# Products of an identity into an idle half bank, between the steps of a recurrence

**Trace summary.** One profiled execution on the slowest core, in us unless ns is written; L12 is line 12 of the kernel. 1 busy time (PEld: TensorE's weight loads), 2 busy tenths in 40 slices (PEclk: granted clock), 3 DMA queues, 4 the chain that ended last, 5 costly groups with the idle time before them and its releaser, 6 DMA issues.

```text
span 516.9 us, 12976 instructions
## 1 busy us (share of the span) xinstructions
PE 468.8 (91%) x4434; PEld 331.0 (64%) x4434; DVE 318.2 (62%) x1197; ACT 264.9 (51%) x881; POOL 33.7 (7%) x108
## 2 busy tenths in 40 slices
PE   4799898799998899998989989998998998999985
PEld 3587686568776677876767766566654564555652
DVE  6766777657767767776766755776337836116631
ACT  3353645423655566545434446743467358774462
POOL 7310101200000201000000000000000000000000
PEclk9899999569999999996985979995599999999997
DMA  8500000000000000000000000000001001001001
GB/s 304 196 0 2 2 0 3 3 0 1 3 0 2 1 2 2 1 1 1 2 0 3 1 1 1 3 2 2 3 1 22 3 2 22 3 4 22 3 3 22
DMA packets 7983, 8.38 MB, mean 16 GB/s; under 512 B 5616, under 2 KB 6896, under 8 KB 7792
## 3 DMA queue, kind: packets, MB, share of 16 engines
q1 hardware_dynamic: 7488, 7.29, 4.4%
q10 hardware_dynamic: 432, 0.27, 0.2%
HBM read 6.44 MB, written 1.05 MB: 14 GB/s over the span
## 4 chain that ended last, share of the span: by engine, by line
PE 76%; ACT 11%; DVE 6%; issue 3%; DMA 2%; POOL 1%; ACTq 0%; SPq 0%; DVEq 0%
PE ybk L971 17%; PE hid L1116 14%; PE cbk L1133 11%; PE ybk L1092 6%; DVE vbk L1438 3%; PE hid L1068 2%; PE hid L1021 2%; ACT hb L819 2%; ACT d L893 2%; PE hid L957 2%; PE hid L1024 2%; ACT hs L897 2%; PE cbk L1068 1%; PE hid L1003 1%; PE hid L996 1%
## 5 line engine op out<-in xcount | busy, mean ns | idle before, releaser
L1133 PEld LDWEIGHTS cbk<-hs,rec 128*128 128x128 f32 x512 | 87.1, 211 | 61.3 <-ACT hs L897 45.1
L1133 PE MATMUL cbk<-hs,rec 128*128 128x8 f32 x512 | 97.6, 263 | 18.7 <-ACT hs L897 16.6
L1116 PE MATMUL hid<-xsp,up 128*128 128x256 f16 x672 | 99.7, 292 | 2.6 <-ACT hb L819 0.9
L1438 DVE TENSOR_TENSOR_SCAN vbk<-d 128x16 f32<-128x16 f32 x256 | 51.2, 200 | 80.4 <-ACT d L893 76.9
L971 PE MATMUL ybk<-hg,down 128*128 128x256 f32 x352 | 100.2, 412 | 0.0
L893 ACT ACTIVATE d<-cbk 128x8 f32<-128x8 f32 x256 | 45.4, 177 | 91.7 <-PE cbk L1133 91.1
L897 ACT ACTIVATE hs<-vbk 128x8 f32<-128x8 f32 x256 | 45.3, 177 | 63.7 <-DVE vbk L1438 62.1
L1116 PEld LDWEIGHTS hid<-xsp,up 128*128 128x128 f16 x672 | 66.7, 110 | 15.7 <-ACT hb L819 3.0
L971 PEld LDWEIGHTS ybk<-hg,down 128*128 128x128 f32 x352 | 63.1, 199 | 6.8 <-DVE hg L1320 0.7
L1433 DVE SCALAR_TENSOR_TENSOR d<-hs,leak,d 128x8 f32<-128x8 f32 x256 | 56.9, 222 | 13.4 <-ACT hs L897 12.9
L1320 DVE TENSOR_TENSOR hg<-hb,hid 128x512 f32<-128x512 f32 x64 | 43.7, 687 | 3.8 <-PE hid L957 3.7
(11 more groups left out here) (192 smaller groups left out, 613.3 us busy)
## 6 DMA issues: line engine op xcount, KB each, us to landing
qz<-up_in SPq DMA_DIRECT2D x3, 512.0 KB, 7.6
kp<-maskr_in SPq DMA_DIRECT2D x1, 1024.0 KB, 12.4
out_dram<-silu SPq DMA_DIRECT2D x4, 256.0 KB, 2.9
x<-x_in SPq DMA_DIRECT2D x7, 128.0 KB, 9.3
down<-down_in SPq DMA_DIRECT2D x1, 768.0 KB, 9.8
att<-att_in SPq DMA_DIRECT2D x1, 751.0 KB, 10.5
down<-down_in SPq DMA_DIRECT2D x1, 640.0 KB, 6.7
qz<-rows SPq DMA_DIRECT2D x32, 2.0 KB, 1.7
```

Source lines behind the costliest of these rows:

```text
L1116: m = pe.matmul(into, up[:, pw, a:a + P], x_part(c, l, px, slice(0, n)), start=j == 0, stop=j == 2)
L1133: pe.matmul(cbk[c % 2][:, o:o + B], wh, hs[:, t, :], start=False, stop=True, skip_group_check=True).then_inc(gate_pre, 1)
L1438: nc.vector.tensor_tensor_scan(vps, d0[:, t % ZR].rearrange("p b o -> p (b o)"), d1[:, t % 2].rearrange("p b o -> p (b o)"), 0.0, ALU.mult ...
```

**Timings so far.**

| | us |
|---|---|
| median of 3 runs | 521.86 |
| lowest, highest | 519.17, 523.8 |
| the profiled execution's own time | 518.71 |
| its span, first to last instruction | 516.9 |
| TensorE busy | 468.8 (91% of the span) |
| VectorE, ScalarE busy | 318.2 (62%), 264.9 (51%) |
| mean granted clock of TensorE | 0.915 |

**Computes.**

```
x = x + MoE_0(x, cond)      # shared expert (silu), router over 8 experts, top 2, gelu experts
x = x + MoE_1(x, cond)      # the same with two shared experts
x = x + scan(x)             # per step: gate = sigmoid(h Wh' + z Wz' + b); h = tanh(h (1 - alpha) + gate z)
x = x + attention(x)        # 16 heads of 8, causal, one image key and value in front, softmax, projection
```

**Modification.** Three edits. First, a function `warming` goes through TensorE's order and works out for each step, from the planned costs, how many products of 0.107 us lift the work in the gap behind it to 0.62 us; MT counts as nothing; the gap behind the last step gets none. Second, so many products of a 128x128 fp16 identity by itself, repeated to 256 columns, are issued right behind the STEP and ahead of the gap's units, with no wait and no semaphore, into columns 256 to 511 of the `cbk` bank that the chunk does not use. Nothing reads them. One such product with start=True stands ahead of the order. Third, as cbk[0] takes these products in the last chunk, it opens to units only after the last step (255) and no more from step 224 on.

```diff
+DENSE = .62
...
-    open_at = {NHT: ("NEW", T - 1), NHT + 1: ("NEW", STARTS[-1]), NHT + 2: ("NEW", T - 1)}
+    open_at = {NHT: ("NEW", T - 1), NHT + 1: ("NEW", T - 1), NHT + 2: ("NEW", T - 1)}
...
+def warming(order):
+    at = [i for i, (key, _) in enumerate(order) if key[0] == "STEP"]
+    out = {}
+    for i, j in zip(at, at[1:]):
+        work = sum(costs(key)["pe"][0] for key, _ in order[i + 1:j] if key[0] != "MT")
+        out[order[i][0][1]] = max(0, round((DENSE - work) / .107))
+    return out
...
                 if bank_of[key] >= NHT:
-                    pe.wait_ge(h_full, STARTS[-1] + 1 if bank_of[key] == NHT + 1 else T)
+                    pe.wait_ge(h_full, T)
...
+            repeats = warming(lists["pe"])
+            same = id16[:].rearrange("p (o n) -> p o n", o=1).broadcast_to([P, 2, P])
+            pe.matmul(cbk[1][:, 256:512], id16[:], same, start=True, stop=True, skip_group_check=True)
             for key, _ in lists["pe"]:
                 if key[0] == "STEP":
...
                     pe.matmul(cbk[c % 2][:, o:o + B], wh, hs[:, t, :], start=False, stop=True,
                               skip_group_check=True).then_inc(gate_pre, 1)
+                    for i in range(repeats.get(t, 0)):
+                        pe.matmul(cbk[(c + 1) % 2][:, 256:512], id16[:], same, start=False, stop=True,
+                                  skip_group_check=True)
```

**After the run.** Faster: a run takes 4.4% less time than it did.

The changed kernel takes 498.61 us (median of 10 runs, 496.04 to 499.08) where the kernel before, run beside it, takes 521.33 (10 runs, 517.35 to 525.61): a ratio of 0.9563 [0.9528, 0.9597]. The prediction was 503.0, with a range of 494 to 513. The profiled execution took 500.08 us, its span is 498.3 and its mean granted clock 0.990 (before: 518.71, 516.9 and 0.915). Ratios, and the 32 runs of the kernel before that are used further on, leave out the slow runs, over 1.5% above the fastest of their kernel.

What follows compares the result with a forecast made beforehand. Steps bound by latency across three engines at full clock, slowed where TensorE's clock halves. Gains of 15.0 us (stretches) and 2.8 (tail) less 1.5 (bank) make 16.3: 518.71 to 502.4 profiled, said as 503, range 494 to 513.

Steps and rivals of the forecast that it cites:

- Rival 1: All gaps: clock doesn't stay up, repeats only lengthen slow gaps; 534 us; chance 0.06 with other losses above 524.
- The stretches: Five half-clock stretches of the recurrence, 46 steps: at full clock 72.33 us become 52.6, 19.7 saved, 15.0 after exceptions.
- MT: Six MT gaps with 6 repeats each: next step's product about 0.3 us late, -1.8 us in all.
- Consumers in line: VectorE and ScalarE operations ahead of the next SCAN or GATE, delayed by repeats: -0.6 us (0 to -4).
- GT after step 44: TensorE's wait for GpSimd's routing before GT: about 1.2 us lies open, -1.2 us (0 to -2).
- The bank: Last chunk: cbk0 closed to units until step 255, some units move to the tail, -1.5 us (+1 to -5).
- the tail: Attention after the recurrence: 6.88 us at half clock there run at full, gain 2.8 us (0 to 3.4).
- If that spread is from falls of the clock: Runs of the kernel before: if so, runs after stand at 502.4 us, if from elsewhere at 505; 503 was said.
- 2: Full A gaps get no repeat; clock still falls ahead of 268 and 347; about 512 us; chance 0.17 with 3.
- 3: Clock stays, but padding delays the chain 0.2 us in each of 59 gaps; 512 us; chance 0.17 with 2.
- 4: Lost bank: all seven units go into the tail, whose order worsens; 507 us; within the forecast's 0.60.
- 5: Everything hides and each step goes at 1.10; 493.6 us, or 496 with MT's price; chance 0.11.

Runs made afterwards that it cites:

- e1: The changed kernel with its bank edit but no repeat issued; 525.8 us, ratio 1.0109 to the kernel before.
- e2: The changed kernel with each repeat of 256 columns replaced by three products of 8 columns; 523.1 us, ratio 0.9971 to the kernel before.
- e11: The changed kernel with each repeat replaced by five products of 8 columns; one run, 528.47 us beside 520.61 for the kernel before.
- e5: The changed kernel with thirteen more repeats after step 44, ahead of GT; 500.64 us, ratio 0.9631 to the kernel before.
- e6: The changed kernel with MT's planned cost counted as work in quarter 1 only (1 repeat there, not 6); 497.48 us, ratio 0.9569 to the kernel before.
- e3: The changed kernel with repeats only in chunks 0 to 6 and the bank as before the change; 507.21 us, ratio 0.9721 to the kernel before.
- e10: The changed kernel with the same repeats issued behind the gap's units, right ahead of the next STEP; 498.26 us, ratio 0.9555 to the kernel before.
- e4: The changed kernel with MT's planned 0.55 us counted as work everywhere (one repeat, not six); 500.57 us, ratio 0.9595 to the kernel before.
- e9: The changed kernel with the edits of e5 and e6 together; 496.89 us (6 runs), ratio 0.9516 to the kernel before.

**Why the prediction was right, and where it was off.**

**The mechanism held.** The clock fell because the gaps lacked large products. With them it stays and the steps go at about 1.10 to 1.2; without them (e1), or with small ones (e2, e11), it falls. Rival 1 is gone. What the prediction read ahead of a fall was looser than it says, though: its stretch from 299.30 holds two whole gaps without a product and then the start of six products of 256 columns, and each A ahead of the fall at 268 has one of 512 columns (both rows are of before).

```profile
301.93 1.00 PE L1116 MATMUL hid<-xsp,up 128*128 128x256 f16 x6
```

```profile
266.29 0.38 PE L1021 MATMUL hid<-mb,twice 128*128 128x512 bf16 x1 [0.17 <-issue]
```

Large products were not absent there; more of them, in the gaps that lacked them, hold the clock, and how many are enough was not measured. The Trainium skill's advice (TensorE: Matmul & The Clock Gate, Why this matters for your kernels) is to leave no long idle gaps between bursts of products. In e11 there was hardly any idle time by the profile, 3.36 of 3.40 us being busy, and the clock fell at the end: for this kernel the measurement decides, and what the gaps are filled with counts.

**The stretches.** 19.7 less the exceptions, 15.0, measured 15.8. That it came so near is in part luck: the 15.8 hold a fall of 1.9 us that was not forecast, made good because the other exceptions in these stretches came to 19.7 - 15.8 - 1.9 = 2.0 us and not to the 4.7 summed. Two of the MT gaps (after steps 177 and 239) and the four late consumers lie outside them. MT: 0.275 us late each, 6 x 0.275 = 1.65, where 1.8 was said. Consumers in line: steps 93 and 100 +0.12 each, 15 and 170 +0.07 each, 0.4 where 0.6 was said. Heavy gaps (after steps 159, 253 and 254): 1.72, 1.25 and 1.35 us from NEW to NEW, 0.9 above three steps at 1.143, where 1.1 was said; in the new order the last two are an X and one S. That order has 222 repeats, 9 more than the prediction counted.

**GT after step 44.** Of open wait 1.2 us was said; at the full clock it is 2.07 - 1.10 = 1.0 (e5). What failed is the step behind it: the forecast let the clock stay at full from 23 us to the tail's end. TensorE, idle for 1.47 us there, was followed by a half-clock stretch; by the prediction's own mark (a half-clock stretch between 50 and 370 us) this step was wrong. It costs 17.75 - 15.85 = 1.9 us in this profile (against e6). As e3 and e6 passed the same wait, and e10 a longer one, at the full clock, the wait alone does not bring the fall, and what decides when it comes stays open.

**The bank.** -1.5 was said. Of before's order and the change's, both with the clock at half at the tail's start, the tails are 149.68 and 150.76 (e1): 1.1 us is what the new order costs there. In the steps e1 has 1.8 less than e3, at the half clock; the term counted what the moved units cost where they go, not what they free, but how much they free at the full clock no run shows. The clock gives the tail 150.76 - 147.74 = 3.0, where 2.8 was said, and 3.0 - 1.1 = 1.9 stands against the 1.3 summed. These are single profiles, and the changed kernel's own two tails, 147.7 and 146.9, differ by 0.8.

**The reference point.** Between 503 and 498.6 lie 4.4 us. The profiles differ by 18.6, not 16.3: 0.8 in the stretches, 0.6 in the tail, 1.1 at the start, less 0.2. The median after lies 1.5 under its profiled run, and 0.6 was added in going from 502.4 to 503. So 3.2 of the 4.4 (1.1, 1.5 and 0.6) come from taking one execution for all. "If that spread is from falls of the clock" was the right branch: over 32 runs of before that were taken beside these kernels the time falls by 3.0 us for each hundredth of mean clock, and off that line the runs differ by 1.3 us (standard deviation) where the times differ by 2.4. From 0.908, the mean of these runs, to the changed kernel's 0.991, the line, carried far beyond its runs, gives some 25 us; the median fell by 22.7. The 2 or so that lack are about MT's delay and the consumers (1.7 + 0.4), which the repeats brought with them; but over all 41 runs that were taken the line is steeper, 3.3 us, and the agreement shows no more than the size. By that line e1's runs, mean clock 0.896, stand 1.1 us too high: the greater part of its 1% is falls.

**The other rivals.** 2 did not come, but quarter 0 needs the repeats of MT to keep it away (e4). 3: 0.4 us at the change's fill. 4: five units left the recurrence and not seven, at 1.1 us in the tail (e1). 5, with MT's price 496, did not come either; 498.61 lies at the lower edge of the forecast's 498 to 507, and it is another kernel, e9, that took 496.9.

**What to carry to other kernels.**

Where a chain of small steps paces a kernel, look at which products TensorE has in the gaps, not at whether it is busy: products without use, sized to the idle time of the gap and put into an idle bank, brought 22.7 us here. Size them to the idle time and stop there, as more than twice as many cost 4.8 us. When the runs of the kernel before differ, look at their mean clock first: a change that holds the clock is worth the mean over their falls, not those of the one profiled run.

**What was unexpected of the hardware.**

The same program falls in other places in each execution: the 32 runs of before had mean clocks from 0.895 to 0.919, and the changed kernel's one fall is absent in two profiles that have the same wait (e3, e6). Products of 8 columns don't hold the clock even if they fill the gap by the profile's busy time (3.36 of 3.40 us, e11).

One GpSimd operation on 16 columns took 1.16 us where its like takes 0.22 (the two routing rows of after). It ends at 94.58, just behind VectorE's product of 1024 columns (L1397, which reads two SBUF tiles), at 94.51. In before, too, the operation beside that product was the long one: 1.08 us, from 95.90 to 96.98, with VectorE's product ending at 96.91. The Trainium skill (SBUF — State Buffer, Who interferes with whom) says that a VectorE instruction with two SBUF inputs contends with a GpSimd instruction that reads SBUF; these traces agree. To move L1397 away from the routing was not tried, so whether it shortens GT's wait is open.
